# Twice normed rows normed from one set of moments, the second layer's probabilities not cleared, and its value product behind its own weights

## What was changed

Three things.

- Where rows are normed twice (stages 1 and 3) the second norm no longer reads `xn`. The variance of `xn` is v/(v+e), with v the variance of `x` and e the epsilon, so both norms in a row equal `(x - mean) * (v*(1+e) + e*e)^-0.5`. VectorE writes both arguments, GpSimd raises all eight columns in one operation in place of four, and `vector_again` writes `xg` or `m_hn` from `x`. The second `bn_stats`, `bn_aggr`, epsilon and GpSimd power are gone. Stage 3 also no longer transposes `xn` or copies `xnT`, and some of its clears and copies on VectorE change places.
- Stage 2 no longer clears the probabilities' buffer on GpSimd (128 partitions x 4096 elements). Its key counts are multiples of 128, so every column read has been written.
- In stage 2 the TensorE v products wait for wv alone; before they waited for wv, bv, bo and wo. VectorE, which adds bv to them, still waits for bv, bo and wo.

```diff
-        self.rstd = sb("n_rstd", [P, NT])
+        self.twice = k in (0, 2)
+        self.var = sb("n_var", [P, 2, NT])
+        self.rstd = sb("n_rstd", [P, 2, NT])
...
-        nc.vector.tensor_scalar(self.mv[:, :, 1], self.mv[:, :, 1], LN_EPS, None, ALU.add).then_inc(self.var_ready, 1)
+        nc.vector.tensor_scalar(self.var[:, 0], self.mv[:, :, 1], LN_EPS, None, ALU.add).then_inc(self.var_ready, 1)
+        if self.twice:
+            nc.vector.tensor_scalar(self.var[:, 1], self.mv[:, :, 1], 1.0 + LN_EPS, LN_EPS * LN_EPS,
+                                    ALU.mult, ALU.add).then_inc(self.var_ready, 1)
...
+    def vector_again(self, dve, out, semaphore):
+
+        for n in range(NT):
+            self.nc.vector.tensor_scalar(out[:, n], self.g.x[:, n], self.mv[:, n, 0:1], self.rstd[:, 1, n:n + 1],
+                                         ALU.subtract, ALU.mult).then_inc(semaphore, 1)
...
     def tensor(self, pe):
         g = self.g
         if self.k == 0:
             pe.wait_ge(self.consts_loaded, 32)
+        elif self.k == 2:
+            return
...
-        pool.wait_ge(self.var_ready, 1)
-        self.nc.gpsimd.tensor_tensor(self.rstd[:], self.mv[:, :, 1], self.g.neghalf[:, 0:NT],
+        k = 2 if self.twice else 1
+        pool.wait_ge(self.var_ready, k)
+        self.nc.gpsimd.tensor_tensor(self.rstd[:, 0:k].rearrange("p k n -> p (k n)"),
+                                     self.var[:, 0:k].rearrange("p k n -> p (k n)"), self.g.neghalf[:, 0:k * NT],
                                      ALU.pow).then_inc(self.rstd_ready, 1)
...
     def scalar(self, act):
         g, nc = self.g, self.nc
         g.tables.use(ACT.Sigmoid if self.k == 0 else ACT.Exp)
+        if self.k == 2:
+            return
...
-        if n == 0:
+        if n == 0 and self.padded:
             act.wait_ge(self.p_zeroed, 1)
...
@@ stage 1, gpsimd and vector
-            pool.wait_ge(var_ready, 1)
-            nc.gpsimd.tensor_tensor(rstd[:], mv[:, :, 1], g.neghalf[:, 0:NT], ALU.pow).then_inc(rstd_ready, 1)
...
-            ch = Chain(dve, ln_step)
-            for n in range(NT):
-                ch.done(nc.vector.bn_stats(stats[:, n], g.xn[:, n]))
-            ch.join()
-            for n in range(NT):
-                ch.done(nc.vector.bn_aggr(mv[:, n], stats[:, n]))
-            ch.join()
-            nc.vector.tensor_scalar(mv[:, :, 1], mv[:, :, 1], LN_EPS, None, ALU.add).then_inc(var_ready, 1)
+            begin.vector_again(dve, xg, xg_ready)
...
-            dve.wait_ge(rstd_ready, 1)
-            for n in range(NT):
-                nc.vector.tensor_scalar(xg[:, n], g.xn[:, n], mv[:, n, 0:1], rstd[:, n:n + 1],
-                                        ALU.subtract, ALU.mult).then_inc(xg_ready, 1)
...
@@ stage 2
-            sp.dma_start(wv[:], w["L1_attn_Wv"]).then_inc(v_loaded, 16)
+            sp.dma_start(wv[:], w["L1_attn_Wv"]).then_inc(wv_loaded, 16)
...
-            nc.gpsimd.memset(at.p[:], 0.0).then_inc(at.p_zeroed, 1)
...
-                    pe.wait_ge(v_loaded, 64)
+                    pe.wait_ge(wv_loaded, 16)
...
-            dve.wait_ge(v_loaded, 64)
+            dve.wait_ge(v_loaded, 48)
...
@@ stage 3, gpsimd and vector
-                m_deviation(m + 1)
...
+            begin.vector_again(dve, m_hn, m_hn_ready)
+            nc.vector.tensor_copy(y[:], g.xn[:]).then_inc(y_started, 1)
+            nc.vector.memset(m_xp, 0.0).then_inc(m_padded, 1)
             nc.vector.memset(xsT[:], 0.0).then_inc(xs_cleared, 1)
-            nc.vector.tensor_copy(y[:], g.xn[:]).then_inc(y_started, 1)
...
-                m_moments_of(m + 3)
...
-                m_normalize(m + 1)
```

More of the change, by code:

```diff
@@ L125, in vector @@
         dve.wait_ge(self.mean_done, NT)
-        nc.vector.tensor_scalar(self.mv[:, :, 1], self.mv[:, :, 1], LN_EPS, None, ALU.add).then_inc(self.var_ready, 1)
+        nc.vector.tensor_scalar(self.var[:, 0], self.mv[:, :, 1], LN_EPS, None, ALU.add).then_inc(self.var_ready, 1)
+        if self.twice:
+            nc.vector.tensor_scalar(self.var[:, 1], self.mv[:, :, 1], 1.0 + LN_EPS, LN_EPS * LN_EPS,
+                                    ALU.mult, ALU.add).then_inc(self.var_ready, 1)
         dve.wait_ge(self.rstd_ready, 1)
         for n in range(NT):
-            nc.vector.tensor_scalar(g.xn[:, n], g.x[:, n], self.mv[:, n, 0:1], self.rstd[:, n:n + 1],
+            nc.vector.tensor_scalar(g.xn[:, n], g.x[:, n], self.mv[:, n, 0:1], self.rstd[:, 0, n:n + 1],
                                     ALU.subtract, ALU.mult).then_inc(self.xn_ready, 1)
@@ L174, in __init__ @@
         self.cols = (keys(units - 1) + P - 1) // P * P
+        self.padded = any(keys(n) % P for n in range(units))
         self.p = sb("p", [P, self.bufs, 2, self.cols])
@@ L728, in l0_stage @@
         null_kv = sb("null_kv", [NULLS, 2 * DH])
-        stats = sb("stats", [P, NT, 6])
-        mv = sb("mv", [P, NT, 2])
-        rstd = sb("rstd", [P, NT])
         xg = sb("xg", [P, NT, D])
@@ L750, in l0_stage @@
         consts_loaded = sem("consts_loaded")
-        ln_step = sem("ln_step")
         dve_step = sem("dve_step")
@@ L755, in l0_stage @@
         zeroed = sem("zeroed")
-        var_ready = sem("var_ready")
-        rstd_ready = sem("rstd_ready")
         xg_ready = sem("xg_ready")
@@ L1146, in l1_stage @@
         qk_loaded = sem("qk_loaded")
+        wv_loaded = sem("wv_loaded")
         v_loaded = sem("v_loaded")
@@ L1502, in l2_ffn_stage @@
         m_ln = sb("m_ln", [P, 2])
-        m_stats = sb("m_stats", [P, NT, 6])
-        m_mv = sb("m_mv", [P, NT, 2])
-        m_rstd = sb("m_rstd", [P, NT])
         def part(tile, at, shape):
@@ L1530, in l2_ffn_stage @@
         m_step = sem("m_step")
-        m_moments = sem("m_moments")
-        m_rstd_ready = sem("m_rstd_ready")
         m_hn_ready = sem("m_hn_ready")
@@ L1820, in scan_sum @@
                 scan_step(m, c, lambda s: mb.add_up(pool, s))
[L1822 to L1825, removed]
             def m_sum(m, u):
@@ L2103, in heads @@
                 return x.rearrange("p (h d) -> p h d", d=DH)
[L2105 to L2115, removed]
             def pads(m):
@@ L2126, in bands @@
                     nc.vector.tensor_copy(band[:], band_f[:]).then_inc(band_ready, 1)
[L2128 to L2134, removed]
             def m_negate(m):
```

## What the kernel has to compute

```python
xn = _layernorm(x)                            # (x - mean) / sqrt(var + 1e-5), in each of four layers
# layer 0, attention
def _layer_norm(x, gamma): return (x - mu) * rsqrt(var + LN_EPS) * gamma
s = _L0_attn_ref(xn, gamma, ...)              # norms xn again, then queries, keys, values
# layer 1, causal attention with 16 heads of 64
q, k, v = xn @ Wq + bq, xn @ Wk + bk, xn @ Wv + bv
pattern = softmax(where(causal, q @ k.T * scale, -1e5))
s = (pattern @ v) @ Wo + bo
# layer 2, two Mamba scans over the row
h = _layernorm(xn, ln_g, ln_b)                # norms xn again
s = gelu(concat(mamba(h, m1), mamba(h reversed, m2)) + xn)
# layer 3: causal attention with 16 heads of 8, without a second norm
```

## Where the time went without the edit

| | |
|---|---|
| time, median of three runs | 1090.85 us |
| profiled execution, slowest core (core 1) | span 1093.7 us; the cores lie between 1086.0 and 1093.7 us |
| busy: PE / PEld / DVE / ACT / POOL | 88% / 62% / 69% / 64% / 33% of the span |
| first `xn` operation of stages 1, 2, 3, 4 | at 6.55, 198.26, 353.99, 969.71 us |
| the four `xn` operations together, stages 1, 2, 3, 4 | 1.19, 4.08, 1.11, 2.66 us |
| granted TensorE clock, 196 to 217 us / 217 to 235 us | 0.50 / 0.96 to 1.00 |
| PE busy, 205 to 211 us / 217 to 223 us | 4.10 of 6 us / 6.00 of 6 us |

### Its profile

One profiled execution on the slowest core, in us unless ns is written; L12 is line 12 of the kernel. 1 busy time (PEld: TensorE's weight loads), 2 busy tenths in 40 slices (PEclk: granted clock), 3 DMA queues, 4 the chain that ended last, 5 costly groups with the idle time before them and its releaser, 6 DMA issues. The chain is left out here.

```text
span 1093.7 us, 22615 instructions; the slowest of 8 cores (1086.0 to 1093.7 us)
## 1 busy us (share of the span) xinstructions
PE 958.7 (88%) x8091; PEld 674.5 (62%) x8091; DVE 750.2 (69%) x1568; ACT 696.8 (64%) x1944; POOL 365.2 (33%) x345
## 2 busy tenths in 40 slices
PE   4899998599997678999999999999999998757997
PEld 3556666246675246667666666676666766634776
DVE  5555553435564778888898888988889887433562
ACT  2665655248875556777777777787777876322673
POOL 3412232112342235443543454454354434210000
PEclk9999999589999779999999999999999998765996
DMA  7000000500000455434532572552454231051000
GB/s 206 27 1 1 1 1 2 165 1 2 1 1 13 131 142 122 110 52 86 143 94 49 97 141 45 119 130 50 84 135 95 63 69 31 1 173 33 1 1 5
DMA packets 36646, 71.75 MB, mean 66 GB/s; under 512 B 11168, under 2 KB 16568, under 8 KB 36536
## 3 DMA queue, kind: packets, MB, share of 16 engines
q1 hardware_dynamic: 36536, 70.31, 27.7%
HBM read 51.16 MB, written 1.05 MB: 48 GB/s over the span
## 5 line engine op out<-in xcount | busy, mean ns | idle before, releaser
L2484 ACT ACTIVATE l2f_p<-ps,l2f_negmax 128x96 f32<-128x96 f32 x384 | 125.4, 340 | 50.1 <-DVE l2f_negmax L2223 49.8
L64 ACT ACT_TABLE_LOAD x109 | 139.8, 1283 | 6.4 <-PEq L37 3.9
L1910 PE MATMUL ps<-l2f_wqkv,l2f_xsT 128*128 128x512 f32 x288 | 142.5, 618 | 1.1 <-ACT l2f_xsT L2431 0.8
L280 POOL TENSOR_TENSOR l_p<-l_p,l_rinv 128x256 f32<-128x256 f32 (+18 forms) x64 | 74.8, 1168 | 199.1 <-DVE l_rinv L274 199.1
L1752 POOL TENSOR_TENSOR l2f_cosd<-l2f_cosd,l2f_rn 128x1024 f32<-128x1024 f32 x48 | 91.3, 1901 | 137.6 <-DVE l2f_cosd L2216 137.6
L1796 POOL TENSOR_TENSOR l2f_p<-l2f_p,l2f_rinv 128x384 f32<-128x384 f32 x96 | 82.4, 858 | 66.9 <-DVE l2f_rinv L2231 66.9
L267 ACT ACTIVATE l_p<-ps,l_negmax 128x128 f32<-128x128 f32 (+27 forms) x160 | 79.5, 503 | 13.8 <-DVE l_negmax L251 12.4
L1947 PE MATMUL ps<-l2f_kT,l2f_qT 64*64 64x96 f32 x1536 | 86.9, 254 | 0.0
L251 DVE TENSOR_REDUCE l_negmax<-ps 128x2 f32<-128x256 f32 (+22 forms) x80 | 61.3, 766 | 32.8 <-PE ps L237 23.4
L1947 PEld LDWEIGHTS ps<-l2f_kT,l2f_qT 64*64 64x64 f32 x1536 | 68.3, 136 | 24.3 <-issue 24.3
L2484 ACT ACTIVATION_READ_ACCUMULATOR l2f_p<-ps,l2f_negmax 128x1 f32 x384 | 78.5, 205 | 0.0
(11 more groups left out here) (271 smaller groups left out, 2127.4 us busy)
## 6 DMA issues: line engine op xcount, KB each, us to landing
mamba_rows<-mamba_low_rank SPq DMA_DIRECT2D x64, 256.0 KB, 8.0
l2f_wqkv<-L_ffn_Wqkv_dram SPq DMA_DIRECT2D x18, 512.0 KB, 8.4
l2f_vw<-l2f_vt SPq DMA_DIRECT2D x24, 384.0 KB, 4.2
l_w<-L_w_dram SPq DMA_DIRECT2D x10, 768.0 KB, 12.6
l2f_vw<-l2f_vt SPq DMA_DIRECT2D x24, 256.0 KB, 3.6
l2f_wo<-L_ffn_Wo_dram SPq DMA_DIRECT2D x6, 512.0 KB
l2f_vw<-l2f_vt SPq DMA_DIRECT2D x18, 128.0 KB, 2.3
l2f_w<-L_ffn_W_dram SPq DMA_DIRECT2D x6, 344.0 KB
```

What stands on the lines that cost most here:

```text
L64: self.nc.scalar.preload_act_table_set(name)
L280: self.nc.gpsimd.tensor_tensor(self.p[:, n % self.bufs, :, 0:nk], self.p[:, n % self.bufs, :, 0:nk], self.rinv[:, n].unsqueeze(2).broadcas ...
L1910: ins = nc.tensor.matmul(g.ps[:, 2 * (k % 2) + hf], xsT[:, WINDOW + t * P:WINDOW + (t + 1) * P], wqkv[:, d % SLOTS, k * HD + hf * 512:k * ...
L2484: ins = nc.scalar.activation(p[:, i % 2, c], g.ps[:, 4, c * KW:(c + 1) * KW], ACT.Exp, bias=negmax[:, s, col:col + 1], accum_out=rowsum[:, ...
```

## Timing with the edit

The kernel needs nearly the same time, 0.42% less.

The changed kernel takes 1088.82 us (median). Its ratio to the kernel before, measured on the same chips, is 0.9958 with a 95% interval of 0.9943 to 0.9972, so it is faster by about 4.6 us (0.0042 of the 1093 us that the kernel before took in that comparison), not by the 6.9 us of the forecast. The time lies just inside the forecast's range of 1080.0 to 1089.0 us. Against the 1090.85 us that stood in the table of before, the median moved by 2.0 us only. Executions in which the cores of one die ran at a lower clock than those of the other are left out of every ratio and every comparison of times here.

What follows compares the result with a forecast made beforehand. The prediction took TensorE to bound the middle of each stage, with the change acting only at three stage beginnings. Gains of 5.5 + 0.9 + 0.5 = 6.9 us gave 1084.0 us, range 1080.0 to 1089.0 us.

Steps and rivals of the forecast that it cites:

- Stage 2, forecast 5.5 us: Start of stage 2: without clear and wo wait, first v product starts near 206.7 us, 4.6 us sooner; 5.5 us counted.
- a microsecond or two more: Start of stage 2: with TensorE's pause gone, its clock, at 0.50 until 217 us, may rise sooner, adding that much.
- Stage 1, forecast 0.9 us: Start of stage 1: the keys' copy, waiting until 17.44 us, can start once constants land at 16.18 us; 0.9 us gained.
- Stage 3, forecast a gain of 0.5 us: Start of stage 3: m_hn transposes move from 359.84 to about 356.3 us, query weights land at 368.31; 0.5 us gained.
- slack: Start of stage 3: sooner Mamba work gains spare time before the query weights land, rather than kernel time; 0.5 us counted.
- its strongest way to the other side: Stage 2 or 3: earlier, broken TensorE work delays its clock's rise, adding 10 us at half rate, ending at 1096 us.

## Afterwards

### Why the prediction missed the size: one stage was undersized, and one had the wrong sign

The change gives two gains and a loss. Cut at the stages' starts, the median core of the profiled executions gains 1.2 us in stage 1 and 7.6 us in stage 2 and is 2.8 us longer in stage 3. With stage 3 alone put back as it was, the kernel measured 0.9929 (0.9903 to 0.9955) and, in a second comparison, 0.9900 (0.9866 to 0.9934) of the time before; the whole change measured 0.9958 (0.9943 to 0.9972). So stages 1 and 2 are worth some 8 to 11 us of about 1093, and stage 3's part costs 3 to 6 us of them. That is the main cause of the small result. Only the second of the two comparisons has an interval clear of the whole change's, and the way from stage 3's part to those 3 to 6 us is shown in part alone, as the last paragraph of this section says.

**Stage 2, forecast 5.5 us, measured 7.6 us.** The mechanism was right. Without GpSimd's clear beside them, VectorE's four xn operations took 1.11 us in place of 4.08; the first v product started at 207.36 us in place of 211.30 us, the forecast having 206.7. The k product ahead of it came 1.4 us sooner on this core (205.78 us, before 207.19), not 2.4, because the first q product waited for its weights and biases until 203.91 us; the forecast had them at 202.8. The Trainium skill, "GPSIMD Engine Reference", section "Key points", says that GpSimd shares its SBUF interfaces with VectorE; the trace agrees, with 4.08 us beside the clear and 1.11 us without it. What was undersized is the clock. TensorE had paused 2.20 us for wo and stood at 1.2 GHz until 217 us; without the pause the granted clock is 0.81 in the stretch from 205 to 211 us and 1.00 from 211 to 217 us. The forecast named that, with "a microsecond or two more", but counted 5.5 us in all, hardly more than the 4.6 us by which it moved the v product (3.9 us measured on that core). With only the v product's wait changed, stage 2 gained 5.1 us from a wait of 2.2 us, and with only the clear removed nothing (ratio 0.9992, 0.9979 to 1.0005), because what TensorE won went into a longer wait for wo: on the core where the k product came 3.3 us sooner that wait was 6.30 us. The parts do not add up: together they gave 7.6.

**Stage 1, forecast 0.9 us, measured 1.2 us.** Right: 192.9 us in place of 194.1, and in the other kernels that were profiled 192.8 to 193.0 us where this part was in and 194.0 to 194.7 us where it was not (median cores). The keys' copy moved from 17.44 to 16.21 us and then hangs on the constants' landing, which VectorE's first use of them at 16.00 us shows. Eight columns of power took 1.64 us, as estimated from four and sixteen (about 1.6).

**Stage 3, forecast a gain of 0.5 us, measured a loss of 3 to 6 us in the kernel's time.** This is the step that failed: the forecast took the Mamba work that comes sooner, ahead of the landing of the query weights, for slack, that is, for free, and counted half a microsecond of gain. The transposes came at 6.9 us into the stage in place of 9.8, 2.9 us sooner where the forecast had 3.5, and the query weights did land later than the earlier work ended. But the time won is not free on TensorE. Its last product ahead of the query products moved from 17.6 to 15.3 us, while the first query product still came at 18.5 us (before 19.1). So its pause there, 0.8 to 1.6 us by core before, became 1.7 to 4.3 us; and on six of eight cores the clock then fell to 1.2 GHz a second time, for 3.4 or 6.8 us, just as the query and key products began. On those six cores the work from the first query product to the Mamba step product took 6.4 to 7.8 us; on the other two, and on every core of the kernel before, it took 4.8 us. The length of the pause alone does not decide it: one core paused 2.7 us and did not fall, another paused 1.9 us and fell. Where the clock did not fall, the first scores came at 38.0 and 40.3 us into the stage, where it fell at 39.8 to 42.8, and before at 39.5 to 40.2. With stage 3's part alone, at the stage's old starting time, five of eight cores fell the same way and the kernel was not faster (1094.5 and 1096.3 us against a median of 1093.7), though its median core was 4 us shorter in these two runs. The nearest thing in the forecast was its strongest way to the other side: broken TensorE work that puts off the rise of the clock, as 10 us and outside its range. What came was a second fall behind a longer pause, on most cores, and smaller.

**The metric is the slowest core.** With stage 3 put back, the median core gained more than the slowest. Over the timed runs (us; the median over all cores of the runs, and the median over the runs of the slowest core's span; the kernel before on the two chips of the experiments, the changed kernel on others):

| kernel | runs | median core | slowest core |
|---|---|---|---|
| before, first chip | 13 | 1088.1 | 1091.9 |
| before, second chip | 13 | 1087.8 | 1092.9 |
| changed | 12 | 1081.9 | 1086.5 |
| changed, stage 3 put back, first chip | 4 | 1077.2 | 1083.8 |
| the same, second chip | 5 | 1075.7 | 1085.4 |

(The spans lie some 1.8 us under the times.) Across chips, so roughly, the median core of the changed kernel gained 6 us and the slowest 5 to 6 (4.6 us by the ratio on its own chips); with stage 3 put back, on the same chip, the median core gained 10.9 and 12.1 us and the slowest 8.1 and 7.5. A loss that hits some cores and not others reaches the metric in full when it hits the slowest.

**What stays open.** How stage 3's part costs 3 to 6 us. In the profiled executions the second fall and the pause cost the median core some 1 us: its last scores of stage 3 begin 572.2 us into the stage, against 571.0 and 570.9 with stage 3 put back. The whole stage was as long with its old program, 615.8 and 614.9 us against 615.5, so the 2.8 us by which it grew are not its own program's alone. They arise mostly behind the last scores, where one stretch at half the clock lasts about 20 us on some cores and 34.1 us on others, in the kernel before as well (two of eight cores). What was shorter with stage 3 put back was the last stage, 117.5 and 121.0 us on the median core against 125.0: it takes about 117.5 us on some cores and 123 to 128 us on others, none of the short kind in the kernel before, three in the changed one, seven and four with stage 3 put back. What decides between them was not found. Nor did taking away the long wait help the time: with the query weights loaded ahead of the constants stage 3 took 611.9 us, but the kernel 0.9948 (0.9930 to 0.9967) of the time before, the same as the changed one, while the rotary tables waited instead and the clock fell at 24 to 26 us on six cores. So it is shown that the kernel is faster without stage 3's part, and seen in the traces that the clock falls behind the longer pause and what that costs there; that this fall is the cause of the 3 to 6 us is not shown.

### What to carry to other kernels

When work ahead of a transfer is sped up and the transfer is not, ask what TensorE does in the time won: if it stands idle, the clock can fall, and the work behind the wait may take as long as the time that was saved (2.3 us won; 1.6 to 3.0 us lost on six of eight cores here). Conversely a short wait removed from TensorE's start of a stage may be worth more than twice its length (2.2 us of wait, 5.1 us of stage). Where two waits end one after the other, removing the first alone gives nothing, so such parts are sized together, and with a slowest-core metric by the worst core. A stage's length can also change where its program did not: look at every stage of every core before a difference in time is put down to the part that was changed.

### What the runs showed of the hardware

- A GpSimd clear of 128 x 4096 elements (3.51 us) beside VectorE's tensor-scalar operations made four of them take 4.08 us in place of 1.11.
- GpSimd's power took 1.01 us for four columns, 1.64 for eight and 2.90 for sixteen, of 128 partitions.
- The eight cores, with the same program, spent between 124 and 148 us of one execution at half the TensorE clock (changed kernel; before 134 to 165 us), and their spans differ by 13 us (1073.8 to 1087.1 us). The same program of the last stage takes 117.3 to 117.6 us on three of these cores and 124.9 to 126.3 us on five. The spread between cores is larger than the whole gain.
